# Expert tiles of 256 rows in place of 512, and contract two tiles behind expand

### What does this kernel compute?

```python
h = _masked_grouped_mm(routed_in.astype(jnp.bfloat16), w_up.astype(jnp.bfloat16), onehot)
h = jnp.square(jax.nn.relu(h.astype(jnp.bfloat16)))
routed_out = _masked_grouped_mm(h.astype(jnp.bfloat16), w_down.astype(jnp.bfloat16), onehot)
```

### Which lines change?

Experts works on tiles of 256 rows, which makes the count 71. Everything that is sized by a tile follows: the rows, the transposed rows, the hidden tile, the PSUM tiles, and the zeros written behind the last row of each expert. There is one output PSUM tile `yp` in place of two. Contract and output lag two tiles behind expand in place of one.

```diff
 XR = 4
-BIG = T * P
+TR = 2
+BIG = TR * P
+LAG = 2
 CAP = B * N + BIG
 TILES = 2 * B * N // BIG + E - 1
...
-        yp = [kit.ps(f"yp{i}", [P, 2, D]) for i in range(T // 2)]
+        yp = [kit.ps(f"yp{i}", [P, 2, D]) for i in range(TR // 2)]
...
                     for j in range(KD):
-                        for t in range(T):
+                        for t in range(TR):
                             last = nc.tensor.transpose(tp[r % 2][:, j, t * P:(t + 1) * P],
...
-                    for i in range(T // 2):
+                    for i in range(TR // 2):
                         if later(k, 1):
 
-                            pe.wait_ge(S["y"], (k - 1) * (T // 2) + (i + 1))
+                            pe.wait_ge(S["y"], (k - 1) * (TR // 2) + (i + 1))
...
-                    if later(k, 1):
-                        contract(k - 1, (r - 1) % RING)
+                    if later(k, LAG):
+                        contract(k - LAG, (r - LAG) % RING)
                 steps(pe, step)
-                contract(TILES - 1, (TILES - 1) % RING)
+                for k in range(TILES - LAG, TILES):
+                    contract(k, k % RING)
...
-                    if later(k, 1):
-                        output(k - 1, (r - 1) % RING)
+                    if later(k, LAG):
+                        output(k - LAG, (r - LAG) % RING)
```

More of the change, by code:

```diff
@@ L975, in pad @@
             eng.dma_start(dram["region"][bass.ds(end, BIG), :].rearrange("(t p) c -> p t c", p=P),
-                          self.tile["zero"][:, :].unsqueeze(1).to_broadcast([P, T, D])).then_inc(sem, 16)
+                          self.tile["zero"][:, :].unsqueeze(1).to_broadcast([P, TR, D])).then_inc(sem, 16)
     def tables(self, nc, dve, ends):
@@ L1514, in experts @@
         ident = kit.sb("identb", [P, P], BF16)
-        rows = kit.sb("rows", [P, RING, T, D], BF16)
+        rows = kit.sb("rows", [P, RING, TR, D], BF16)
         xT = kit.sb("xT", [P, RING, KD, BIG], BF16)
@@ L1518, in experts @@
         hid = kit.sb("hid", [P, RING, M, BIG], BF16)
-        y = kit.sb("y", [P, RING, T, D], BF16)
+        y = kit.sb("y", [P, RING, TR, D], BF16)
         tp = [kit.ps(f"tp{i}", [P, KD, BIG], BF16) for i in range(2)]
         hp = [kit.ps(f"hp{m}", [P, BIG]) for m in range(M)]
-        yp = [kit.ps(f"yp{i}", [P, 2, D]) for i in range(T // 2)]
+        yp = [kit.ps(f"yp{i}", [P, 2, D]) for i in range(TR // 2)]
         S = {n: kit.sem(n) for n in (
@@ L1552, in step @@
                 def step(k, r, follow):
-                    hold(sp, S["y"], (k + 1) * (T // 2))
+                    hold(sp, S["y"], (k + 1) * (TR // 2))
                     sp.dma_start(dram["done"][bass.ds(k * BIG, BIG), :].rearrange("(t p) c -> p t c", p=P),
@@ L1669, in output @@
                         hold(act, sent[r], (k // RING) * 16)
-                    for i in range(T // 2):
-                        act.wait_ge(S["yp"], k * (T // 2) + (i + 1))
+                    for i in range(TR // 2):
+                        act.wait_ge(S["yp"], k * (TR // 2) + (i + 1))
                         nc.scalar.copy(y[:, r, 2 * i:2 * i + 2, :], yp[i][:, :, :]).then_inc(S["y"], 1)
@@ L1688, in _ @@
                 steps(act, step)
-                output(TILES - 1, (TILES - 1) % RING)
+                for k in range(TILES - LAG, TILES):
+                    output(k, k % RING)
 def merge(nc, a, keep, dram, X_all, out):
```

### Where does the old version spend its time?

The page is one execution under the profiler, slowest core; times in us unless marked ns, Lnnn a source line. Parts: engine busy times, 40 slices in busy tenths (PEclk is TensorE's granted clock), DMA queues, the critical chain, the costliest instruction groups (busy, mean ns, idle before and its releaser), DMA issues. The chain is left out here.

```text
span 1548.4 us, 36217 instructions
## 1 busy us (share of the span) xinstructions
PE 1418.4 (92%) x9827; PEld 921.3 (59%) x9847; DVE 1227.4 (79%) x4456; ACT 739.5 (48%) x1720; POOL 426.4 (28%) x463
## 2 busy tenths in 40 slices
PE   7999989999999999999999996999993699969997
PEld 4566656666666666666666663666663455636665
DVE  4877769999999999999999996888885455514444
ACT  2344435655556565555556552333323477723322
POOL 2445420000000000000001011567766000067773
PEclk9999999999999999999999998677665899989998
DMA  5866553333433343333333354975653344455553
GB/s 169 281 201 200 176 158 100 89 90 95 116 102 88 95 114 93 97 88 101 89 94 94 91 157 126 241 263 197 227 173 115 116 143 144 132 151 157 164 173 93
DMA packets 165631, 216.44 MB, mean 140 GB/s; under 512 B 20160, under 2 KB 121424, under 8 KB 165584
## 3 DMA queue, kind: packets, MB, share of 16 engines
q1 hardware_dynamic: 122480, 167.63, 36.8%
q10 hardware_dynamic: 31920, 28.06, 5.4%
q0 software_dynamic: 11184, 20.20, 4.8%
HBM read 133.43 MB, written 85.28 MB: 141 GB/s over the span
## 5 line engine op out<-in xcount | busy, mean ns | idle before, releaser
L928 ACT ACTIVATE att_prob<-att_t 128x512 f32<-128x512 f32 (+3 forms) x1024 | 401.4, 438 | 308.7 <-PE att_t L860 305.1
L796 DVE CUSTOM_DVE_ANT_0 att_scaled<-att_s,table 128x512 f32<-128x512 f32 (+3 forms) x1024 | 472.8, 493 | 8.0 <-PE att_s L844 8.0
L857 PE MATMUL att_t<-ident,att_shifted 128*128 128x128 f32 x2560 | 419.1, 277 | 15.9 <-DVE att_shifted L807 15.2
L807 DVE TENSOR_SCALAR att_shifted<-att_scaled,att_top 128x512 f32<-128x512 f32 (+3 forms) x1024 | 363.6, 390 | 0.0
L857 PEld LDWEIGHTS att_t<-ident,att_shifted 128*128 128x128 f32 x2560 | 297.3, 141 | 78.0 <-issue 34.9
L844 PE MATMUL att_s<-K,Q 96*128 96x512 bf16 (+3 forms) x1024 | 247.8, 304 | 5.6 <-POOL att_identb L778 5.6
L860 PE MATMUL att_t<-att_future,att_identb 128*128 128x128 bf16 x1024 | 224.1, 219 | 0.0
L766 POOL COPY att_V<-X_all 128x256 f32 (+1 forms) x64 | 25.7, 403 | 680.3 <-PE att_o L873 680.3
L873 PE MATMUL att_o<-att_prob,att_V 128*32 128x512 f32 (+3 forms) x2048 | 190.3, 444 | 1.3 <-ACT att_ctxT L906 1.3
L1761 POOL DMA_INDIRECT merge_routed<-done_d,slot x128 | 127.4, 995 | 195.0 <-POOLq L1548 156.3
L1209 POOL DMA_INDIRECT region_d<-feed_rows,feed_place x128 | 143.1, 1118 | 69.2 <-issue 49.4
(11 more groups left out here) (162 smaller groups left out, 1721.9 us busy)
## 6 DMA issues: line engine op xcount, KB each, us to landing
ctx_d<-att_ctxT ACTq DMA_DIRECT2D x64, 256.0 KB, 2.0
q_d<-proj_part SPq DMA_DIRECT2D x32, 384.0 KB, 2.5
k_d<-proj_part SPq DMA_DIRECT2D x32, 384.0 KB, 2.8
Q<-q_d SPq DMA_DIRECT2D x64, 192.0 KB, 2.9
K<-k_d SPq DMA_DIRECT2D x64, 192.0 KB, 3.4
exp_rows<-region_d ACTq DMA_DIRECT2D x39, 256.0 KB, 2.8
done_d<-exp_y SPq DMA_DIRECT2D x39, 256.0 KB, 2.2
proj_x<-in_x SPq DMA_DIRECT2D x16, 512.0 KB, 5.0
```

The costliest lines, as they stand in the source:

```text
L796: last = nc.vector.tensor_tensor_reduce(scaled[:, r, c:c + w], s_ps[r][:, c:c + w], table[:, g, h, N - w:N], 1.0, 0.0, ALU.mult, ALU.max, ...
L807: last = nc.vector.tensor_scalar(shifted[:, r, c:c + w], scaled[:, r, c:c + w], 0.0, top[:, r, i:i + 1], ALU.max, ALU.subtract)
L857: last = nc.tensor.matmul(t_ps[u % 2][:, c:c + P], shifted[:, u % SLOTS, c:c + P], ident[:, :], start=True, stop=c not in diagonal, is_tra ...
L928: nc.scalar.activation(out, src, ACT.Exp).then_inc(exped, 1)
```

### How fast was the old version?

| what | value |
|---|---|
| median of 3 runs | 1549.42 us (1546.75 to 1551.77) |
| the profiled execution's own time | 1550.13 us |
| its span | 1548.4 us |
| busy in the span: PE, DVE, ACT, POOL | 92%, 79%, 48%, 28% |
| experts: first expand matmul starts | 1211.82 us |
| experts: last output copy ends | 1355.4 us |
| 1300 to 1320 us: PE, DVE, ACT busy | 17.93, 9.51, 14.59 us of 20, TensorE clock 1.00 |
| merge: first matmul starts | 1366.77 us |

### Did it help?

Slower: a run takes 6.9% more time than it did.

The changed kernel takes 1655.65 us (median of 4 runs, 1651.88 to 1656.98), the kernel before 1548.63 us beside it: a ratio of 1.0685, with a 95% interval of 1.066 to 1.071. It is slower by 107 us where 27 were forecast.

What follows compares the result with a forecast made beforehand. The prediction took ScalarE's stream, 2.4 us a round with the recurrence near at 2.2, to bound experts: 71 rounds are 170 us, 27 us more than before, giving 1576 us, range 1560 to 1597.

Steps and rivals of the forecast that it cites:

- the handover to TensorE stays 0.37: Experts stage: expand starts 0.37 us after the next tile's transposed rows are copied, at 256 rows as at 512.
- the recurrence over the engines: Experts chain of relus, last square, xT copy, next expand and its first relu; 3.41 us from relu to relu before.
- the loop's extra: ScalarE's stream in the experts loop: some 0.3 us more up to the output copy.
- 82% more rounds; a round must take 2.02 us to break even: Experts stage: 71 rounds of 256 rows replace 39 of 512; break-even is 143.6 / 71 = 2.02 us a round.
- The recurrence alone: 2.2 us: Experts round at 256 rows: relus 0.95 us, shorter square and expand, xT copy some 0.4, handover 0.37; 2.2 us.
- ScalarE needs 2.4 us: ScalarE per experts round: relus 0.95 us, row load 0.6, some 0.3 in the loop, output copy 0.59; 2.4 us.
- A lower TensorE clock lies at the top of the range: Shorter matmuls might lower TensorE's clock; that case lies at the top of the range, 1597 us.
- Contracting two tiles behind removes no wait: Experts contract: the hidden tile of one tile back is ready before TensorE comes to it, so more lag gains nothing.

### Why was the prediction wrong?

The changed kernel takes 1655.65 us against 1548.63 before. The forecast was 1576 us, from 71 rounds of 2.4 us. The direction was right and the size was not: a round of the loop takes 3.63 us, as one of 512 rows did (3.65).

**The main cause of the measured outcome.** TensorE loads the number of the tile's expert into a register twice for every tile, ahead of expand and ahead of contract, and works out addresses from it. These instructions take as long for 256 rows as for 512; the loads have a median of 303 and 302 ns. With them taken out the 256-row kernel took 1565.18 us (one run), 90.5 us less; taken out of the 512-row kernel they gave 7.1 us (1541.08 against 1548.16). So 83 of the 107 us are this stream, which long matmuls hid and short ones don't. One load more per tile cost 47.5 us, 0.67 us for each of 71.

**The step that failed: "the handover to TensorE stays 0.37".** The prediction summed the recurrence over the engines and ScalarE's stream, and had TensorE start its expand 0.37 us after the transposed rows were ready. In the changed kernel that takes 1.36 us in the mean of the loop, because TensorE's stream isn't there yet. The term missing was a third sum, over TensorE's control instructions. It could have been seen: the trace before has holes labelled issue on TensorE, its 78 register loads with a median of 302 ns, and in its loop steps of 3.5 to 4.0 us where the recurrence gives 3.41. The prediction took the loop's extra only for ScalarE.

**"82% more rounds; a round must take 2.02 us to break even": right.** There are 71 rounds, and even without register loads one takes 2.26 us.

**"The recurrence alone: 2.2 us": right, though it wasn't the bound.** With the register loads gone, relus start 2.17 us apart where no output copy is in the way. Inside the sum two terms were off against each other: 0.13 us from the transposed rows to the expand instead of 0.37, and 0.43 us from expand to relu instead of 0.21. Both go back to one misreading: the row of the expand it was read from lacks its first matmul. By the first weight load the two were 0.14 and 0.65 us in the kernel before, not 0.37 and 0.42; their sum was right.

**"ScalarE needs 2.4 us": not the bound either.** Without its register load the kernel took 1655.76 us, no change. In the changed kernel ScalarE is busy 46 of 100 us. Only once TensorE's loads are gone does its output copy delay every other step, to 2.3 or 2.4 us, for a mean of 2.26.

**What the forecast was near to.** Its 27 us are close to the price of smaller tiles without TensorE's register loads, where the two tile sizes differ by 24 us. Part of that is luck: a round takes 2.26 us there and not 2.4, 10 us less over 71 rounds, and the 512-row kernel gains 7 us by the same cut.

**"A lower TensorE clock lies at the top of the range": it came, and cost nothing.** The granted clock was 0.92 in the changed kernel, against 1.00 before. A step at 1.00 took 3.55 us and one at 0.52, at the same place of the loop, 3.53 us.

**"Contracting two tiles behind removes no wait": right within what was measured.** With one tile of lag the kernel took 1648.8 us (ratio to before 1.0634 to 1.0681, against 1.066 to 1.071 with two), still 100 us slower than before, with steps of 3.60 in place of 3.63 us.

**The loop adds its share.** With the loop written out, loads in place, the kernel took 1606.05 us and a step 2.85 us. No run takes out both the loop and the loads. Their savings of 50 and 90 us can't add up, as without the loads alone a step is already at or near the 2.2 us of the recurrence.

The Trainium skill, "Advanced Engine Details and Errata", section Sequencer Loop, has the sequencer push engine instructions into a queue, and execute control instructions in ucode. The traces agree: in the 512-row kernel a register load starts at 1303.54 us, while weight loads of the contract queued ahead of it still start up to 1304.15 us. There taking TensorE's loads and address instructions out saves 0.16 us a step (3.65 to 3.49); with 256 rows it saves 1.37 us (3.63 to 2.26).

The Trainium skill, "DMA: Bandwidth & Descriptors", section Latency and other measured facts, puts the floor of a `tensor_load` at about 600 ns. The trace of the changed kernel has its 142 loads on TensorE at 295 to 587 ns, with a median of 303 ns, below that floor, and here the measurement decides. The 0.67 us that one load more cost a tile is that of the load together with the two control instructions behind it and the time between them.

### What carries over to other kernels?

Before making tiles smaller, write down one sum more than those of the data: for each engine the register loads, address instructions and waits of its stream for one tile. That sum doesn't shrink with the tile, and in these runs it was nearly hidden where the tile's work was long (0.16 us a step at 512 rows) and not where it was short (1.37 us at 256). Where a step keeps its length though its work has halved and every engine is idle part of the time, read the holes labelled issue, and try the kernel with the runtime value made a constant: it is a one-line cut that prices the stream.

### What did the runs show of the hardware?

- A register load from SBUF on TensorE's stream took 295 to 587 ns by the trace, median 303. With two control instructions behind it, one more for each tile cost 0.67 us of kernel time when the stream paced the loop, against 0.82 us for six matmuls of 256 columns in the run without loads. The same kind of load on ScalarE's stream, which had slack, cost nothing.
- From 1225 to 1325 us TensorE's granted clock, which moves between the levels of 1.2 and 2.4 GHz, was 0.92 on average in the changed kernel, 0.63 with one load more for each tile, which makes the holes between the matmuls longer, and 1.00 with the loop written out. The step length didn't follow it: 3.55 and 3.53 us at 1.00 and 0.52 in the changed kernel, and 4.20 us at both 1.00 and 0.50 with the load more.
- Within the loop of four steps, the step that takes in the jump is longer: the starts of expand in the changed kernel are on average 3.5, 3.5, 3.5 and 4.0 us apart in turn.
- A record missing from the trace can move a reading: a row of an expand with 5 matmuls in place of 6 started 0.23 us behind its first weight load, so that the time ahead of the expand read 0.23 us too long and the time from it to the relu as much too short.
